# FFN rows turned by transposing transfers, a cross-attention product in 512 columns, and the arctanh series by products, in a decoder layer

## What was changed

- For tiles 0 to 11 `XQT`, `HT`, `copy_XQ` and `copy_HT` are gone. ScalarE packs the row in place in SBUF from every second 16-bit word to dense bf16 (`pack_x`, `pack_h`), and a transposing transfer, issued by SP, turns it from `xg` into `xqT` (`turn_x`) or from `hg` into `hqT` (`turn_h`). The next row may be written to `xg` or `hg` once that transfer has landed. Tiles 12 to 15 keep TensorE's way. The 24 transfers share SP's queue with the stores of the output tiles, in one written order.
- `V_` makes each quarter's product as one matmul of 512 columns instead of two of 256.
- `T2_` takes its heads in another order, four of the same contraction size in a row.
- The powers of the arctanh series are made by repeated products instead of one power instruction with a table of exponents.
- The written orders of all engines are new, and some PSUM banks are swapped.

```diff
+TURNED = 12
 ...
-        ps_WF = small[0]
+        ps_WF = small[1]
         ps_WB = small[1]
-        ps_S3 = small[0]
+        ps_S3 = small[1]
         ps_Z = (wide[2], wide[1])
         ps_B = (wide[1], wide[2], wide[1], wide[0])
         ps_V = (wide[2], wide[2])
         ps_T1 = (wide[2], wide[0])
-        ps_A = (wide[0], wide[2])
-        ps_C = (wide[0], wide[2])
-        ps_Z_last = (wide[1], wide[0])
-        ps_HT_last = (wide[1], small[0])
+        ps_A = (wide[1], wide[2])
+        ps_C = (wide[2], wide[1])
+        ps_Z_last = (wide[0], wide[1])
+        ps_HT_last = (wide[0], wide[2])
 ...
+        xg_whole = xg.rearrange("p w d -> p (w d)").bitcast(BF16)[:, 0:2 * D]
+        hg_whole = hg.bitcast(BF16)[:, 0:FF]
 ...
+            def turn_x(n):
+                sp.wait_ge(a_px, n + 1)
+                since(sp, p_Z2, n)
+                sp.dma_start_transpose(out=xqT[:], in_=xg_whole).then_inc(d_qT, 16)
+            def turn_h(n):
+                sp.wait_ge(a_ph, n + 1)
+                since(sp, p_O3, n)
+                sp.dma_start_transpose(out=hqT[:], in_=hg_whole).then_inc(d_hT, 16)
+            def store(n):
                 sp.wait_ge(v_ln3, n + 1)
                 sp.dma_start(out[n], x3[n % 2]).then_inc(stored[n % 2], 16)
+            turn_x(0); turn_h(0); turn_x(1); turn_x(2); turn_h(1); store(0); turn_x(3)
+            ...
+            store(14); store(15)
 ...
-                for i in range(PAIRS):
+                for i in range(PAIRS // 2):
                     for u in range(2):
-                        for e in range(2):
-                            c = (i + e * PAIRS // 2) % PAIRS
+                        for e, c in ((0, i), (1, i + PAIRS // 2), (1, i), (0, i + PAIRS // 2)):
 ...
-                for c in range(2):
+                for e in range(2):
                     for r in range(2):
                         rows = slice(r * L, (r + 1) * L)
-                        for e in range(2):
-                            mm = pe.matmul(ps_V[half][e * L:(e + 1) * L,
-                                                      r * 512 + c * D:r * 512 + (c + 1) * D],
-                                           kv[rows, b, :], C_sb[rows, 2 * half + c, e, :],
-                                           start=True, stop=True)
+                        mm = pe.matmul(ps_V[half][e * L:(e + 1) * L, r * 512:(r + 1) * 512], kv[rows, b, :],
+                                       C_sb[rows, 2 * half:2 * half + 2, e, :], start=True, stop=True)
 ...
-                pe.wait_ge(a_qT, n + 1)
+                if n < TURNED:
+                    pe.wait_ge(d_qT, 16 * (n + 1))
+                else:
+                    pe.wait_ge(a_qT, n + 1 - TURNED)
 ...
-                pe.wait_ge(a_hT, n + 1)
+                if n < TURNED:
+                    pe.wait_ge(d_hT, 16 * (n + 1))
+                else:
+                    pe.wait_ge(a_hT, n + 1 - TURNED)
 ...
+            def pack_x(n):
+                act.wait_ge(a_qx, n + 1)
+                act.activation(xg_whole, xg16, ACT.Copy, bias=-HALF_BIAS).then_inc(a_px, 1)
+            def pack_h(n):
+                act.wait_ge(a_qh, n + 1)
+                act.activation(hg_whole, hg16, ACT.Copy, bias=-HALF_BIAS).then_inc(a_ph, 1)
 ...
-                exponents, coefs = (series[:, k:k + 1, :].to_broadcast([P, 3, TERMS]) for k in range(2))
-                link(pool.tensor_tensor(terms[:], mean.rearrange("p (w o) -> p w o", o=1)
-                                        .to_broadcast([P, 3, TERMS]), exponents, ALU.pow))
-                link(pool.tensor_tensor(terms[:], terms[:], coefs, ALU.mult))
+                link(pool.tensor_tensor(square, mean, mean, ALU.mult))
+                link(pool.tensor_tensor(terms[:, 0], mean, square, ALU.mult))
+                for k in (1, 2, 4):
+                    link(pool.tensor_tensor(terms[:, k:2 * k], terms[:, 0:k], prep[:, 6:7, :]
+                                            .to_broadcast([P, k, 3]), ALU.mult))
+                    if k < 4:
+                        link(pool.tensor_tensor(square, square, square, ALU.mult))
+                link(pool.tensor_tensor(terms[:], terms[:], series.rearrange("p (k o) -> p k o", o=1)
+                                        .to_broadcast([P, TERMS, 3]), ALU.mult))
                 for k in (4, 2, 1):
-                    link(pool.tensor_tensor(terms[:, :, 0:k], terms[:, :, 0:k], terms[:, :, k:2 * k],
-                                            ALU.add))
-                link(pool.tensor_tensor(acc, terms[:, :, 0], mean, ALU.add))
+                    link(pool.tensor_tensor(terms[:, 0:k], terms[:, 0:k], terms[:, k:2 * k], ALU.add))
+                link(pool.tensor_tensor(acc, terms[:, 0], mean, ALU.add))
 ...
-                since(pool, p_XQT, n)
+                since(pool, d_qT, 16 * min(n, TURNED))
+                since(pool, p_XQT, n - TURNED)
 ...
-                since(pool, p_HT, n)
+                since(pool, d_hT, 16 * min(n, TURNED))
+                since(pool, p_HT, n - TURNED)
```

More of the change, by code:

```diff
@@ L306, in _ @@
                 sp.dma_start(xT[:, b], a["xT"][:, b]).then_inc(ld_xT[b], 16)
-            for n in range(TILES):
+            def turn_x(n):
[7 more added lines that the diff above has]
+            def store(n):
                 sp.wait_ge(v_ln3, n + 1)
                 sp.dma_start(out[n], x3[n % 2]).then_inc(stored[n % 2], 16)
+            turn_x(0); turn_h(0); turn_x(1); turn_x(2); turn_h(1); store(0); turn_x(3)
+            turn_h(2); turn_x(4); store(1); turn_h(3); turn_x(5); turn_h(4); store(2); turn_x(6)
+            store(3); turn_h(5); store(4); turn_x(7); turn_h(6); turn_x(8); turn_h(7); turn_x(9)
+            turn_h(8); store(5); store(6); turn_x(10); store(7); turn_h(9); turn_x(11); store(8)
+            turn_h(10); store(9); turn_h(11); store(10); store(11); store(12); store(13)
+            store(14); store(15)
             for k in range(2):
@@ new lines, in _ @@
+            O1(1, a_AT, 2); L1(4, v_bl, 3); WT(2, v_y1, 2); L2(0, v_bl, 4); O1(2, a_AT, 3)
+            S3(v_xlo, 1); L1(5, a_L1, 5); PT1(3, v_sub2, 1); X1T(1, c_mean, 2); C_(0, v_bl, 2)
+            WT(3, v_y1, 3); C_(1, a_L1, 6); L2(1, a_PT1, 4); O1(3, a_AT, 4); V_(1, 0, a_C, 1)
+            X1T(2, v_xlo, 2); PT2(0, v_sub2, 2); V_(0, 0, a_V1, 1); L1(6, a_C, 2)
+            PT1(4, a_PT2, 1); Q(4, v_xlo, 3); WT(4, v_y1, 4); L2(2, a_PT1, 5); O2(0, a_AT, 5)
+            PT1(5, v_sub2, 3); B_(0, 1, a_L1, 7); X1T(3, a_Q, 5); PT2(1, a_PT1, 6)
@@ new lines, in _ @@
+            O1(4, v_y2, 1); L2(3, a_PT2, 2); WT(5, v_y1, 5); B_(1, 1, a_V0, 1); Q(5, v_xlo, 4)
+            L1(7, v_bl, 5); O1(5, a_AT, 6); L1(8, a_L1, 8); V_(1, 1, v_bl, 6); PT1(6, v_sub2, 4)
+            O2(1, v_y1, 6); B_(2, 1, a_L1, 9); B_(3, 1, a_PT1, 7); WT(6, v_y2, 2)
+            X1T(4, a_Q, 6); V_(0, 1, a_V1, 2); O1(6, a_AT, 7); PT2(2, v_bl, 8); X1T(5, v_xlo, 5)
+            Z_(0, 0, None, a_V0, 2); Z_(1, 0, None, v_bl, 7); L2(4, a_PT2, 3); O2(2, v_y1, 7)
+            PT2(3, v_sub2, 5); V_(1, 2, v_g1, 1); L1(9, v_g2, 1); L2(5, a_PT2, 4)
@@ new lines, in _ @@
+            O2(3, v_y2, 3); PT1(7, v_sub2, 6); O3(0, v_xlo, 6); Z_(0, 1, None, a_V1, 3)
+            L1(10, a_L1, 10); WT(7, v_y2, 4); PT1(8, a_PT1, 8); X1T(6, v_y3, 1); O1(7, a_AT, 8)
+            PT2(4, a_PT1, 9); Z_(1, 1, None, a_L1, 11); WT(8, v_y1, 8); L2(6, a_PT2, 5)
+            O1(8, a_AT, 9); V_(0, 2, v_g1, 2); Q(6, v_xlo, 7); Z_(0, 2, None, a_V0, 3)
+            Z_(1, 2, None, v_g2, 2); O2(4, v_y1, 9); PT2(5, v_sub2, 7); O3(1, a_Q, 7)
+            B_(0, 2, v_g2, 3); X1T(7, v_y3, 2); PT1(9, a_PT2, 6); Z_(0, 3, None, v_g1, 3)
@@ new lines, in _ @@
+            X1T(8, v_xlo, 8); L2(7, a_PT1, 10); O2(5, v_y2, 5); L1(11, v_bl, 9)
+            V_(1, 3, v_g1, 4); PT2(6, v_sub2, 8); WT(9, v_y2, 6); Z_(1, 3, None, a_L1, 12)
+            B_(1, 2, a_V1, 4); PT1(10, a_PT2, 7); O1(9, a_AT, 10); B_(2, 2, v_g2, 4)
+            B_(3, 2, a_PT1, 11); O3(2, v_xlo, 9); WT(10, v_y1, 10); V_(0, 3, v_bl, 10)
+            O1(10, a_AT, 11); Q(7, v_y3, 3); L1(12, v_bl, 11); Z_(0, 4, None, a_V0, 4)
+            O2(6, v_y1, 11); PT2(7, v_bl, 12); Z_(1, 4, None, a_L1, 13); O3(3, a_Q, 8)
@@ new lines, in _ @@
+            L2(8, a_PT2, 8); X1T(9, v_y3, 4); O2(7, v_y2, 7); PT1(11, v_sub2, 9)
+            L1(13, v_g2, 5); V_(1, 4, v_g1, 5); L2(9, a_PT1, 12); WT(11, v_y2, 8)
+            V_(0, 4, a_V1, 5); X1T(10, v_xlo, 10); O1(11, a_AT, 12); PT1(12, v_sub2, 10)
+            Z_(0, 5, None, a_V0, 5); Z_(1, 5, None, a_L1, 14); WT(12, v_y1, 12)
+            PT2(8, a_PT1, 13); O1(12, a_AT, 13); L1(14, v_g2, 6); L2(10, a_PT2, 9)
+            O3(4, v_xlo, 11); O2(8, v_y1, 13); PT2(9, v_sub2, 11); Z_(0, 6, None, v_g1, 6)
@@ new lines, in _ @@
+            Z_(1, 6, None, a_L1, 15); PT1(13, a_PT2, 10); X1T(11, v_y3, 5); O2(9, v_y2, 9)
+            L2(11, a_PT1, 14); WT(13, v_y2, 10); B_(0, 3, v_g2, 7); Z_(0, 7, None, v_g1, 7)
+            O1(13, a_AT, 14); L1(15, v_bl, 13); O3(5, v_xlo, 12); V_(1, 5, v_g1, 8)
```

(149 more changed lines are left out.)

238 lines of the change are left out of this document (26 added, 212 removed).

## The program it belongs to

```
x = layernorm(x + attn(x))      # 16 heads against 64 latent keys, top 4, softmax, weighted latents + V, Wo
x = layernorm(x + xattn(x))     # 16 heads over 64 compressed context rows of the batch
x = layernorm(x + ffn(x))

q(x, g)  = act_quant(rmsnorm(x, g))                    # rows rounded to whole numbers in -128..127
t(w)     = round(tanh(w / (mean|w| + 1e-8))) * arctanh(mean|w|)
h        = silu(q(x, g1) @ t(w1).T) * (q(x, g2) @ t(w2).T)        # 1024 wide
ffn(x)   = q(h, g3) @ t(w3).T
```

## Baseline

| what | value |
|---|---|
| median of 3 runs | 349.58 us (349.52 to 349.66) |
| the profiled execution | 349.29 us, span 347.6 us |
| TensorE busy | 330.5 us, 95% |
| VectorE busy | 287.0 us, 83% |
| ScalarE busy | 281.4 us, 81% |
| GpSimd busy | 251.9 us, 72% |
| TensorE, FFN hidden row transposes (L594, tiles 0 to 15) | 124 + 4 instructions, 9.6 + 0.4 us busy |
| TensorE, FFN input row transposes (L571) | 64 instructions, 6.3 us busy |
| TensorE, `V_` (L539) | 256 instructions, 17.5 us busy |
| ScalarE, copies of the turned rows (L926, L888) | 15 x 1019 ns, 16 x 591 ns |
| GpSimd, an addition in the series (L1320) | 3 instructions, 196 to 210 ns |
| chain that ended last, share of the span | PE 60%, DVE 18%, POOL 10%, issue 8%, ACT 3% |

### Profiler output for the unedited kernel

The page is one execution under the profiler, slowest core; times in us unless marked ns, Lnnn a source line. Parts: engine busy times, 40 slices in busy tenths (PEclk is TensorE's granted clock), DMA queues, the critical chain, the costliest instruction groups (busy, mean ns, idle before and its releaser), DMA issues.

```text
span 347.6 us, 7479 instructions
## 1 busy us (share of the span) xinstructions
PE 330.5 (95%) x2539; PEld 243.4 (70%) x2539; DVE 287.0 (83%) x718; ACT 281.4 (81%) x535; POOL 251.9 (72%) x228
## 2 busy tenths in 40 slices
PE   8999999999789899999999999999999999999893
PEld 4767776787567676787777767777778777666341
DVE  2667296999599999898789999999889877998882
ACT  2857899886479399888988898988987988999783
POOL 3357536999889698898658888779749757577561
PEclk9999999999999999999999999999999999999999
DMA  7999700000000000000000000000000000000001
GB/s 224 414 412 417 270 0 2 0 4 2 0 0 3 1 2 0 17 0 4 15 2 17 16 3 1 17 0 18 2 0 18 15 3 15 15 2 16 18 16 45
DMA packets 5653, 17.58 MB, mean 51 GB/s; under 512 B 624, under 2 KB 3056, under 8 KB 4720
## 3 DMA queue, kind: packets, MB, share of 16 engines
q1 hardware_dynamic: 5616, 17.12, 12.9%
HBM read 15.02 MB, written 2.10 MB: 49 GB/s over the span
## 4 chain that ended last, share of the span: by engine, by line
PE 60%; DVE 18%; POOL 10%; issue 8%; ACT 3%; POOLq 0%; DVEq 0%; ACTq 0%
PE wide L524 9%; PE small L562 8%; PE wide L583 5%; PE wide L508 4%; PE wide L445 3%; PE small L432 3%; PE wide L457 3%; PE small L480 3%; PE small L606 3%; PE small L484 3%; PE wide L539 3%; PE wide L550 2%; DVE m L1073 2%; PE small L469 2%; PE wide L355 2%
## 5 line engine op out<-in xcount | busy, mean ns | idle before, releaser
L562 PE MATMUL small<-V_sb,PT_sb 128*128 128x256 f32 x256 | 58.5, 381 | 1.3 <-DVE y_row L1104 1.3
L562 PEld LDWEIGHTS small<-V_sb,PT_sb 128*128 128x128 f32 x256 | 47.7, 190 | 8.9 <-DVE y_row L1104 1.5
L1339 POOL TENSOR_TENSOR Ls<-Ls,m 128x1024 f32<-128x1024 f32 x16 | 32.3, 2019 | 29.0 <-DVE mask L1087 29.0
L524 PE MATMUL wide<-B_sb,x1T 128*128 128x512 f32 x192 | 49.6, 407 | 0.0
L1073 DVE MAX8 m<-Ls 128x8 f32<-128x64 f32 x256 | 33.9, 210 | 11.5 <-ACT Ls L774 10.4
L1402 POOL TENSOR_TENSOR region_c<-region_c,region_q 128x1024 f32<-128x1024 f32 (+1 forms) x17 | 32.3, 1902 | 13.8 <-DVE region_c L1197 11.6
L524 PEld LDWEIGHTS wide<-B_sb,x1T 128*128 128x128 f32 x192 | 35.4, 188 | 9.8 <-issue 1.2
L1354 POOL TENSOR_TENSOR Ls<-Ls,mask 128x1024 f32<-128x1024 f32 x16 | 37.8, 2365 | 1.3 <-ACT Ls L787 0.5
L1377 POOL TENSOR_TENSOR P<-P,r 128x1024 f32<-128x1024 f32 x16 | 32.6, 2036 | 6.8 <-DVE r L1141 6.8
L1346 POOL TENSOR_TENSOR mask<-mask,r 128x1024 f32<-128x1024 f32 x16 | 30.4, 1902 | 8.0 <-DVE r L1096 6.9
L583 PE MATMUL wide<-tern,region_k 128*128 128x512 bf16 x128 | 32.1, 379 | 0.7 <-ACT region_k L888 0.6
(11 more groups left out here) (184 smaller groups left out, 868.7 us busy)
## 6 DMA issues: line engine op xcount, KB each, us to landing
region_q<-in_wqx SPq DMA_DIRECT2D x1, 2048.0 KB, 16.7
region_c<-in_woTx SPq DMA_DIRECT2D x1, 2048.0 KB, 8.5
out_x<-region_q SPq DMA_DIRECT2D x16, 128.0 KB, 1.7
first<-in_xT SPq DMA_DIRECT2D x7, 256.0 KB, 9.9
region_c<-in_wkcqT SPq DMA_DIRECT2D x1, 1536.0 KB, 11.6
region_r<-in_wqkr SPq DMA_DIRECT2D x1, 1024.0 KB, 7.5
region_r<-in_w1T SPq DMA_DIRECT2D x1, 1024.0 KB, 11.0
region_t<-in_w2T SPq DMA_DIRECT2D x1, 1024.0 KB, 12.8
```

Of the source, the lines that this page charges most:

```text
L524: mm = pe.matmul(ps_L2[:, r * 512:(r + 1) * 512], x1T[:, u, k, :], B_sb[:, s, w, k, r * 512:(r + 1) * 512], start=(u == w == k == 0), stop ...
L562: mm = pe.matmul(ps_O2[:, 0:D], PT2_sb[:, c, :], V_sb[:, c, :], start=(c == 0), stop=(c == PAIRS - 1))
L1339: pool.tensor_tensor(heads(Ls[n % 2][:]), heads(Ls[n % 2][:]), over_heads(m8[:, :, 0:1]), ALU.subtract).then_inc(g_d1, 1)
```

## A guess before measuring

The prediction took TensorE to set the pace in the middle until VectorE binds. Its terms summed to 12 us, less a third 8 us, so 349.6 - 8 = 341.6 us; it predicted 341.5 us, range 334 to 350.

## Timing with the edit

Run time went down by 2.2%.

The changed kernel takes 341.94 us (340.68 to 342.95, 4 runs) against 349.55 us (349.34 to 349.66, 4 runs): a ratio of 0.9781, 95% interval 0.9765 to 0.9797, so 7.6 us faster. The profiled execution is the longest of the four, 342.95 us with a span of 341.2 us; TensorE's granted clock is 0.86 in its first 25 us, where the kernel before has 1.00.

A forecast was written before the change was run, and what follows sets the result against it.

The forecast's parts named there:

- TensorE sets the pace in the middle: From 150 to 200 us TensorE is busy for all 50 us; time taken off it shortens the path until VectorE binds.
- 8.3 us for the 144 transposes: Row transposes of twelve tiles leave TensorE, each tile 0.69 us by distance to the next start: 8.3 us.
- less a third: Cut on the summed 12 us: VectorE keeps its work, so more of its waits will show; 8 us left.
- `V_` in 512 columns: V streams the same columns; 0.1 us gained for each of its 16 calls, 1.6 us.
- `T2_` regrouped: The regrouped T2 was to gain under 1 us.
- The series of small products: GpSimd, 75 to 100 us: power instruction of 5.2 us becomes products of 1.4 us; about 1.5 of 3.8 reach the end.
- A turn of 2 to 4 us fits in: Transposing transfers of packed rows, 128 and 256 KB: a tile comes only every 17 us or so, leaving room.
- The rival that the forecast priced at 357 us: Transposing transfers take say 10 us; products and next rows wait, losing 0.64 us in each of 24 turns; slower, chance 0.13.
- The sum: All gains together come to 12 us, a third taken off leaves 8 us: 349.6 - 8 = 341.6 us.

The follow-up runs named there:

- the small parts: The kernel before with `V_` in 512 columns, the regrouped `T2_` and the series by products alone, old orders and TensorE's transposes kept: 348.33 us, ratio 0.9974.

## Review

### Why the prediction came out near the time, and which steps of it missed

The forecast was 341.5 us, in a range of 334 to 350 us; the kernel took 341.94 us, against 349.55 us before. The main cause is TensorE's time: the 144 row transposes of twelve tiles are gone from the engine that sets the pace. With the same number of transposes put back on TensorE and nothing else changed, the kernel takes 348.18 us, so they are worth 6.2 us of the 7.6. Most of the rest is the regrouped `T2_`, 1.2 us shorter from its start to the next. The transposes' time could be given back because the engines' orders were written anew around the transfers: with the turning alone in the old orders the kernel takes 367.3 us, and 358.62 us with the transfer queue's order fitted to them.

- **TensorE sets the pace in the middle: right.** It was busy for all of the 50 us from 150 to 200 us, and in the changed kernel it is still the busiest, with 49.5 us.
- **8.3 us for the 144 transposes, by the distance to the next start (0.45 us for the eight of a hidden row, 0.24 us for the four of an input row), less a third, as VectorE would bind sooner: right in kind, the cut somewhat too large.** 6.2 us arrived, three quarters. The chain that ended last has less of TensorE (60% of the span before, 44% after) and more of VectorE (18%, then 24%) and ScalarE (3%, then 8%), which fits the reason for the cut; no run tests VectorE's part. The busy times of the groups, 7.4 + 4.7 = 12.1 us for as many transposes put back, would have misled, since they count the overlap of neighbouring instructions.
- **`V_` in 512 columns, 0.1 us a call, 1.6 us: wrong.** The group takes 17.4 us after 17.5 us, and a call took 1.03 us to the next start before (191.76 to 192.79 us) and 1.02 us after (200.13 to 201.15 us). As many columns took as long in half as many instructions.
- **`T2_` regrouped, under 1 us: slightly too small.** From its start to the next step's it went from 5.88 to 4.68 us, 1.2 us. `T2_`, `V_` and the series by products together, in the old orders and with TensorE's transposes, made the kernel 1.2 us faster (348.33 against 349.52 us).
- **The series of small products, 3.8 us shorter on GpSimd and 1.5 of them at the end: wrong.** GpSimd was the busiest engine from 75 to 100 us, 23.6 of 25 us, but that share did not price the series: with the power instruction put back in the changed kernel, GpSimd's series takes 5.6 us in place of 3.3, and the kernel 342.09 us, 0.15 us more and within its own spread. In the old orders the products made the series only 0.3 us shorter (7.6 to 7.3 us), as three of them took 1.2 to 2.3 us in place of 0.2 and ended only behind long instructions of VectorE.
- **A turn of 2 to 4 us fits in, since a tile comes only every 17 us: the size and the outcome right, the reason wrong.** In the changed kernel no engine is seen waiting for a turn. A turn lands in 2.5 us for an input row and 3.1 us for a hidden row. But the time between two tiles is filled with other steps in a fixed order, so what counts is the gap between a row's pack and its product in that order. In the old orders TensorE and GpSimd waited 24 us in sum for turns (7.1 + 1.6 and 10.5 + 4.8 us with the fitted queue), and the kernel was 9.4 us slower than before. From the start of a turn to its product the new orders leave 3.8 us or more, the old ones at the least 2.6 us. With every turn made twice in the new orders the kernel takes 369.57 us, 1.15 us more for each turn, of which up to 0.35 us can be the granted clock (0.974 in place of 0.996, an estimate from these and the spans). The rival that the forecast priced at 357 us, for transfers of some 10 us, comes about with transfers of 3 us when the orders are the old ones.
- **The sum: near by cancelling, so by luck in part.** The forecast added up 12 us and cut a third. Of the 12, the terms for `V_` and the series, 3.1 us together, did not come, and the transposes gave 6.2 of 8.3. What was measured adds up as 6.2 us for the transposes and, in the old orders, 1.2 us for `T2_`: 7.4 of 7.6 us. What the new orders did for the time apart from making room for the turns is small: with the transposes' time put back the changed kernel is 1.3 us faster than before, about what the small parts gave alone.

The page "VectorE: DVE Perf Modes" of the Trainium skill, section "The three transpose paths", gives 390 ns for a 128 x 128 block of bf16 on TensorE and 1309 ns by a transposing transfer. The trace bears out the order of the two, with 0.24 us for four blocks on TensorE, counted to the next start, against 2.5 us by a transfer, and it shows how the transfer grows: 3.1 us for eight blocks.

### What to carry to other kernels

A transposing transfer can take over transposes when the engine that makes them is the bottleneck, but it turns engine time into latency: here 2.5 to 3.1 us a turn against 0.24 to 0.45 us. Look first at the gap between producer and consumer in the written order of every engine, and at the queue, whose head can hold up a turn that is ready; move the consumer and the next write of the buffer behind it together with the change, or it costs more than it gives. Price time taken off a pipelined engine by the distance between starts, and test the price by putting idle work of the same kind back. Before pricing a shorter instruction on an engine with a high busy share, look for who waits for it. And read the granted clock beside a slower time: a kernel that waits more can also run at a lower clock.

### What the runs showed of the hardware that was not expected

- A transposing transfer keeps SP's queue longer than a plain store of 128 KB, 1.2 us against 0.57 us (0.33 us for some stores), and is made of small packets: 24 turns took the count from 5653 to 24852, and that of packets under 512 B from 624 to 19824. The timeline of SP in the kernel with the turning alone and the queue not fitted:

```profile
154.79 1.23 SPq L324 DMA_TRANSPOSE region_k<-region_c  x1
156.08 0.57 SPq L329 DMA_DIRECT2D out_x<-region_q  x1
```

- The order of small matmuls alone changed their time: the 64 instructions of `T2_` took 5.88 us, from their start to the next step's, when the contraction size went between 128 and 64 rows after every two products (15 changes), and 4.68 us when it went after every four (7 changes), 0.15 us for each change saved. The page "TensorEngine Tiling (Array Packing)" of the Trainium skill, section "Key Properties", says that a change of tiling mode drains the engine, which would make such changes cost time; the trace agrees, though no run changed the grouping without also changing which halves follow each other.
- GpSimd's power instruction on 24 elements a partition took 4.2 us when put back in the changed kernel, and a product of the same size 0.24 us there. In the kernel before they took 5.2 and 1.25 us, with VectorE making weights ternary at the same time. With the small parts alone in the old orders, three of GpSimd's small instructions that met a long one of VectorE took 1.18, 1.16 and 2.29 us and ended within 0.1 us behind it (at 82.16, 85.07 and 87.44 us, VectorE's at 82.10, 84.98 and 87.37 us); the same three took 0.19, 0.23 and 0.21 us in the changed kernel, where those instructions of VectorE ran at other times.
- TensorE's granted clock fell behind stretches in which it waited: to 0.50, which is its lower level of 1.2 GHz, from 280 to 285 us with every turn made twice, after 10 us with 6.2 us busy, and to 0.68 from 320 to 325 us with the turning alone and the queue not fitted, after 5 us with 2.3 us busy.
